# Row maxima three periods ahead of the scores instead of five, and tile 0's rows of maxima moved by two queues inside the projections

## The chip, the cores and the metric

The kernel runs on the eight cores of one Trainium2 chip. Each batch element has four cores: two with the role HIGH (window attention) and two with the role LOW (global attention over pooled keys). The time is device microseconds of the slowest core; the LOW cores set it, since the HIGH cores are done after about 580 us. Shown times are medians over runs, and one further execution is profiled.

Engines are named PE (TensorE matmul; PEld is its weight load), DVE (VectorE), ACT (ScalarE), POOL (GpSimd) and SP (SyncE, which here issues DMAs). L1161 is line 1161 of the kernel before.

## The reference, cut to what matters

Layer 0 adds to `x` the output of an attention block on the group-normalised `x`. Half of its twelve heads attend inside 2x2 windows (`_hifi`); the other six attend from all 9216 pixels to 2304 averaged pixels (`_lofi`), which is the part that the change touches:

```python
q = (x.reshape(Bx, N, C) @ Wl_q).reshape(Bx, N, L_HEADS, HEAD_DIM).transpose(0, 2, 1, 3)
xp = x.reshape(Bx, Hx // WS, WS, Wx // WS, WS, C).mean(axis=(2, 4))
kv = (xp.reshape(Bx, M, C) @ Wl_kv).reshape(Bx, M, 2, L_HEADS, HEAD_DIM)
...
attn = jnp.einsum('bhnd,bhmd->bhnm', q, k) * SCALE
attn = jax.nn.softmax(attn, axis=-1)
out = jnp.einsum('bhnm,bhmd->bhnd', attn, v)
```

The softmax needs the largest score of each pixel's row. Layer 1 is a displaced depthwise convolution; it follows and is not touched.

## The kernel before, in words

A LOW core runs, one block after the other: group statistics, `low_projections` (q, k and v of all six heads, with the maxima of tile 0), `global_attention`, the output projection and the convolution. Between blocks all engines meet.

`global_attention` works on 36 tiles (6 heads by 6 chunks of 1536 pixels). A tile has 18 key blocks of 128, taken as nine pairs. In each pair PE does the weighing of the pair two before (L1172, probabilities times v), then six score matmuls (L1161) with max units set between them. ACT turns each score bank into probabilities by an exponential (L1237); there are three score banks. POOL adds the two key blocks of a pair with an accumulating DMA (the join, L1285) and adds that to the running sum of the tile (L1300). At pair 5 PE folds the previous tile's sum (L1180), for which POOL's last add must be done.

The scores come out with the row's maximum already subtracted: q's ring (`q_ring`, four slots, one for each tile in flight) holds, besides 96 rows of q, two rows (96 and 97) with the negative maxima as a coarse and a fine part, against two constant rows in `k_ring`. So the first score of a tile has to wait until these two rows of its slot have landed (`m_in`, L1156).

The maxima of a tile are found ahead, during the tile before: 45 max units of PE (L1148: plain scores without the subtraction), each read by DVE as a maximum (L1363). Five units make a period, and a pair normally carries one period. `max_units` (L1050) says which units are due at which pair: `MAX_FIRST` is the one period done before the first score, and each pair of the run named in `EXTRA_AT` (counted over all tiles, pair 0 of tile 0 being 0) carries two periods, so each such pair brings the maxima one period further ahead. When the last unit of a tile has been read, DVE makes the two rows (`split_max`, L1365 to L1378) in `max_split`, and SP's `move_max` (L1082) stores `max_split` in four DMAs (L1087) in HBM, waits for them, and loads the rows into the ring with one DMA (L1092). PE's next max units use the bank in which DVE turns the maxima, so they wait for L1378.

SP's order in a tile t is: load q for tile t + 3 (once the scores of tile t - 1 are done), in the second tile of a head the next head's keys and values, in tiles 32 and 33 an early part of the attention output, then `move_max(t + 1)`, then the save of tile t - 1's output.

For tile 0 the maxima are found in `low_projections`, and DVE makes the rows there (`split_max0`, ending at L889); `move_max(0)` at the start of `global_attention` moves them. Five max units of tile 1 (L1148) stand before the first score on PE.

```python
    EXTRA_AT = (3, 12, 21, 30)
...
            n = PAIRS * t + pair
            first = MAX_FIRST + PERIOD * (n + sum(at < n for at in EXTRA_AT))
            return range(min(first, MAX_UNITS), min(first + PERIOD * (2 if n in EXTRA_AT else 1), MAX_UNITS))
```

Of the kernel before, what the change touches and what calls it, by code (L numbers as in the profile page):

```python
# [548 lines left out]
def low_projections(nc, roles, x, x_ring, wh, wl, mean_rstd, q_dram, k_dram, v_dram, q_ring, k_ring, v_ring, max_split, step_value):  # L549
# [3 lines left out]
    H, D, PIX = q_dram.shape[1], q_dram.shape[2], q_dram.shape[3]  # L553
# [14 lines left out]
    QB = TOK // LANES  # L568
# [37 lines left out]
    with ExitStack() as ctx:  # L606
# [3 lines left out]
        def sem(name):  # L610
            return ctx.enter_context(nc.semaphore(name))
# [15 lines left out]
        summed, ph_done, pl_done = sem("pool_summed"), sem("ph_done"), sem("pl_done")  # L627
        unit_done, act_evac, dve_evac = sem("lunit_done"), sem("lact_evac"), sem("ldve_evac")
        q_saved, kv_saved = sem("q_saved"), sem("kv_saved")
        shift_set, rows_set, v0_in = sem("shift_set"), sem("rows_set"), sem("v0_in")  # L630
        q0_in, k0_in, max0_filled, max0_read, split0 = sem("q0_in"), sem("k0_in"), sem("max0_filled"), sem("max0_read"), sem("split0")
        block = ctx.enter_context(nc.Block())

        @block.sync
        def _(sp):
            def load_x(s):
                if s >= 2:

                    sp.wait_ge(xn_done, CT * (s - 1))
                for ct in range(CT):  # L640
                    sp.dma_start(x_ring[:, s % 2, ct, :], x[ct * LANES:(ct + 1) * LANES, s * TOK:(s + 1) * TOK]).then_inc(x_loaded[s % 2], 16)

            def save_q(s, mt):

                sp.wait_ge(dve_evac, lows_through(unit_no(s, ("q", mt, QN - 1))))
                if s < FIRST and mt == 0:
                    for row, part in ((0, 0), (D, 0), (2 * D, 1)):
                        sp.dma_start(q_ring[row:row + D, s, :], q_st[0:D, 0, part, :]).then_inc(q0_in, 16)
                for part in range(2):
                    dst = q_dram[part, mt * HPM:(mt + 1) * HPM, :, s * TOK:(s + 1) * TOK].rearrange("h d n -> (h d) n")  # L650
                    sp.dma_start(dst, q_st[:, mt, part, :]).then_inc(q_saved, 16)

            def save_kv(s):

                sp.wait_ge(dve_evac, lows_through(unit_no(s, KV_UNITS[0])))
                if s > 0:
                    sp.wait_ge(k0_in, 48 * s)
                for row, part in ((0, 0), (D, 1), (2 * D, 0)):
                    sp.dma_start(k_ring[row:row + D, 0, s * WIN:(s + 1) * WIN], k_st[0:D, s % 2, 0, part, :]).then_inc(k0_in, 16)
                for mt in range(MT):  # L660
                    sp.wait_ge(dve_evac, lows_through(unit_no(s, KV_UNITS[mt])))
                    for part in range(2):
                        dst = k_dram[part, mt * HPM:(mt + 1) * HPM, :, s * WIN:(s + 1) * WIN].rearrange("h d n -> (h d) n")
                        sp.dma_start(dst, k_st[:, s % 2, mt, part, :]).then_inc(kv_saved, 16)

                sp.wait_ge(act_evac, unit_no(s, KV_UNITS[-1]) + 1)
                sp.dma_start(v_ring[:, 0, s * WT * D:(s + 1) * WT * D].rearrange("p (w d) -> p w d", d=D),
                             v_st[:, s % 2, :, 0:D]).then_inc(v0_in, 16)
                for w in range(WT):
                    at = (s * WT + w) * D  # L670
                    sp.dma_start(v_dram[:, :, at:at + D].rearrange("h p d -> p h d"),
                                 v_st[:, s % 2, w, :].rearrange("p (h d) -> p h d", d=D)).then_inc(kv_saved, 16)

            with sp.If(roles["sync"] == LOW):
                load_x(1)
                for s in range(CHUNKS):
                    if s + 2 < CHUNKS:
                        load_x(s + 2)
                    if s == CHUNKS - 1:
                        save_kv(s)  # L680
                    for mt in range(MT):
                        save_q(s, mt)
                    if s < CHUNKS - 1:
                        save_kv(s)

                sp.wait_ge(q0_in, 48 * FIRST)
                sp.wait_ge(k0_in, 48 * CHUNKS)
                sp.wait_ge(v0_in, 16 * CHUNKS)
                sp.wait_ge(q_saved, 16 * 2 * MT * CHUNKS)
                sp.wait_ge(kv_saved, 16 * KV_LOADS * CHUNKS)  # L690
# [57 lines left out]
        def _(act):  # L748
# [51 lines left out]
            with act.If(roles["scalar"] == LOW):  # L800
                for ct in range(CT):
                    high_part(0, ct)
                for s in range(CHUNKS):
                    for n in range(UNITS):
                        if n == pooled_at(s):
                            pooled_high(s)
                        if n in HIGH_BEHIND and s + 1 < CHUNKS:
                            what, ct = HIGH_BEHIND[n]
                            if what == "x":
                                normalise(s + 1, ct)  # L810
                            else:
                                high_part(s + 1, ct)
                        move(s, n)

        @block.gpsimd
        def _(pool):
# [22 lines left out]
        def _(dve):  # L839
# [39 lines left out]
            def split_max0():  # L879

                dve.wait_ge(max0_read, PAIRS0 * CHUNKS)
                dve.wait_ge(split0, 1)
                nc.vector.tensor_reduce(tile0[:, 0:QB], part0[:, :, :], AX.X, ALU.max).then_inc(split0, 1)
                dve.wait_ge(split0, 2)
                nc.vector.transpose(rows0[:, :], tile0[:, :]).then_inc(split0, 1)
                dve.wait_ge(split0, 3)
                nc.vector.tensor_scalar(max_split[:, 0, :], rows0[:, :], -1.0 / step_value, None, ALU.mult).then_inc(split0, 1)
                dve.wait_ge(split0, 4)
                nc.vector.scalar_tensor_tensor(max_split[:, 1, :], rows0[:, :], -1.0 / step_value, max_split[:, 0, :],  # L889
                                               ALU.mult, ALU.subtract).then_inc(split0, 1)  # L890
                dve.wait_ge(split0, 5)

            with dve.If(roles["vector"] == LOW):
                nc.vector.memset(tile0[:, :], 0.0).then_inc(split0, 1)
# [20 lines left out]
def global_attention(nc, roles, q_dram, k_dram, v_dram, m_dram, att_dram, att_early, q_ring, k_ring, v_ring, max_split, step_value):  # L915
# [40 lines left out]
    MAXU = QB // QB_PATTERN * PERIOD * len(PATTERN)  # L956
    MAX_UNITS = MAXU * (TILES - 1)
    MAX_FIRST = PERIOD
    EXTRA_AT = (3, 12, 21, 30)
    assert MAXU == PERIOD * PAIRS  # L960
    MAX_AT = {0: 1, 2: 2, 4: 1, 5: 1}

# [10 lines left out]
    with ExitStack() as ctx:  # L973
# [3 lines left out]
        def sem(name):  # L977
            return ctx.enter_context(nc.semaphore(name))
# [81 lines left out]
        def _(sp):  # L1060
# [20 lines left out]

            def move_max(t):  # L1082

                if t > 0:
                    sp.wait_ge(m_ready, t)
                for i in range(4):
                    sp.dma_start(m_dram[t, :, :, i, :], max_split[32 * i:32 * i + QB, :, :]).then_inc(m_saved, 16)  # L1087
                sp.wait_ge(m_saved, 64 * (t + 1))
                if t > 0:

                    sp.wait_ge(m_in, 16 * t)
                sp.dma_start(q_ring[3 * D:3 * D + 2, t % SLOTS, :].rearrange("s (c i r) -> s c i r", i=4, r=32), m_dram[t].rearrange("c s i r -> s c i r")).then_inc(m_in, 16)  # L1092

            def save_o(t):
# [3 lines left out]
                sp.dma_start(att_dram[h * D:(h + 1) * D, at:at + QT].rearrange("d (q n) -> q d n", q=4), o_norm[:, :]).then_inc(o_saved, 16)  # L1098

            with sp.If(roles["sync"] == LOW):  # L1100
                move_max(0)
                for t in range(TILES):
                    if t > 0:
                        if t + SLOTS - 1 < TILES:
                            load_q(t + SLOTS - 1)
                    c = t - (TILES - CHUNKS) - 2
                    if 0 <= c < EARLY:

                        sp.wait_ge(o_saved, 16 * (TILES - CHUNKS + c + 1))
                        sp.dma_start(att_early[:, c, :, :], att_dram[:, c * QT:(c + 1) * QT].rearrange("(t p) n -> p t n", p=att_early.shape[0])).then_inc(early_in, 16)  # L1110
                    if t % CHUNKS == 1 and t // CHUNKS + 1 < HEADS:
                        load_kv(t // CHUNKS + 1)
                    if t + 1 < TILES:
                        move_max(t + 1)
                    if t > 0:
                        save_o(t - 1)
                save_o(TILES - 1)

                sp.wait_ge(o_saved, 16 * TILES)

                sp.wait_ge(early_in, 16 * EARLY)

        @block.tensor
        def _(pe):
# [27 lines left out]
            def scores(t, u):  # L1152
                n = unit_turn(t, u)
                if u == 0:

                    pe.wait_ge(m_in, 16 * (t + 1))  # L1156
                if n >= SCORE_BANKS:

                    pe.wait_ge(drained, n - SCORE_BANKS + 1)
# [167 lines left out]
        def _(dve):  # L1327
# [37 lines left out]
            def split_max(t):  # L1365
# [4 lines left out]
                dve.wait_ge(dve_step, SMALL * (t - 1) + 2)  # L1370
                nc.vector.transpose(max_rows[:, :], tile_max[:, :]).then_inc(dve_step, 1)
                dve.wait_ge(dve_step, SMALL * (t - 1) + 3)
                if t > 0:

                    dve.wait_ge(m_saved, 64 * t)
                nc.vector.tensor_scalar(max_split[:, 0, :], max_rows[:, :], -1.0 / STEP, None, ALU.mult).then_inc(dve_step, 1)
                dve.wait_ge(dve_step, SMALL * (t - 1) + 4)
                nc.vector.scalar_tensor_tensor(max_split[:, 1, :], max_rows[:, :], -1.0 / STEP, max_split[:, 0, :],  # L1378
# [443 lines left out]
```

## Time and profile before

| what | value |
|---|---|
| median of 3 runs | 1763.3 us (1761.94 to 1765.47) |
| profiled execution, its time | 1762.14 us |
| its span on the slowest core (core 6) | 1760.2 us |
| spans of the other LOW cores | 1754.4, 1757.1, 1757.2 us |
| mean granted clock of the LOW cores | 0.974 to 0.977 |
| PE, DVE, POOL, ACT busy | 90%, 82%, 79%, 67% of the span |
| first score to end of the last | about 222 to 1644 us |

The span is from the first to the last instruction of the slowest core; the execution's own time is 1.9 us longer. Busy time is a share of the whole span, in which stages with different limits lie beside each other, so the argument goes by windows and by the instructions in order of time. In a window's row the numbers are the stretch in us, its length, the busy time of each engine with its number of instructions, the granted clock of PE as a share of full speed, the busy share of the 16 DMA engines, and GB/s. In a timeline row an SPq entry is the issuing of a DMA; its landing is later. What stands in brackets is the idle time of the engine before the instruction and what ended it.

### The profile page before, as it was taken

To read this page: it belongs to the slowest core of one execution; us is meant where nothing else is said; L and a number is where in the kernel's file an instruction comes from. 1 tells how busy PE (TensorE), PEld (TensorE's weight loads), DVE (VectorE), ACT (ScalarE), POOL (GpSimd) and SP (SyncE) were. 2 spreads that over 40 slices of the span, in tenths; PEclk is the share of its full clock that TensorE was granted. 3 is DMA by queue.
4 is the path that set the end of the run, shared out by engine and by line. 5 is a ranking of instruction groups with operands and counts; after the bars stand their busy time and mean duration, and the time that the engine had idled before them with its cause. 6 is when DMAs were issued, how large, how long until landed. Compare 5 with 4: busy or idle time off the path is not lost. (4 is left out here: it accounts for less than half of the span.)

```text
span 1760.2 us, 28640 instructions; the slowest of 8 cores (578.9 to 1760.2 us)
## 1 busy us (share of the span) xinstructions
PE 1586.5 (90%) x10806; PEld 628.2 (36%) x10806; DVE 1441.0 (82%) x2129; ACT 1182.3 (67%) x2226; POOL 1392.8 (79%) x702
## 2 busy tenths in 40 slices
PE   0199799999999999999999999999999999998568
PEld 0055432333333333333333333333333333332248
DVE  7678787998889889888888988889889888970194
ACT  1288365777777777777777777777777777767442
POOL 3156246889998999999999899999899999889430
PEclk9999898999999999999999999999999999999778
DMA  9656357989999999999999999999999999999486
GB/s 288 242 155 206 87 119 161 185 180 191 198 198 204 199 200 198 197 199 201 202 198 199 207 197 194 200 201 204 199 202 203 195 196 199 207 200 191 100 238 148
DMA packets 113291, 338.43 MB, mean 192 GB/s; under 512 B 51226, under 2 KB 58746, under 8 KB 112026
## 3 DMA queue, kind: packets, MB, share of 16 engines
q0 software_dynamic: 45936, 250.89, 71.9%
q1 hardware_dynamic: 66986, 84.74, 16.7%
q8 instruction: 88, 1.44, 0.3%
q10 hardware_dynamic: 224, 0.88, 0.1%
q14 instruction: 57, 0.47, 0.1%
HBM read 57.80 MB, written 25.88 MB: 48 GB/s over the span
## 5 line engine op out<-in xcount | busy, mean ns | idle before, releaser
L1363 DVE TENSOR_REDUCE part_max<-max_ps 128x1 f32<-128x512 f32 x1575 | 1149.9, 789 | 146.0 <-PE max_ps L1148 145.8
L1237 ACT ACTIVATE probs<-score_ps 128x512 f32<-128x512 f32 x1944 | 1001.4, 607 | 336.8 <-PE score_ps L1161 329.0
L1300 POOL TENSOR_TENSOR prob_sum<-prob_sum,probs 128x1536 f32<-128x1536 f32 x247 | 999.4, 4046 | 6.3 <-DMA probs<-probs 6.1
L1161 PE MATMUL score_ps<-q_ring,k_ring 98*128 98x512 f16 x1944 | 648.8, 384 | 17.8 <-DMA q_ring<-maxima 6.2
L1148 PE MATMUL max_ps<-k_ring,q_ring 96*128 96x512 f16 (+1 forms) x2100 | 619.8, 360 | 18.7 <-DVE max_split L1378 7.3
L1172 PE MATMUL out_ps<-probs,v_ring 128*32 128x384 f32 x5184 | 488.1, 494 | 0.0
L1285 POOL DMA_DIRECT2D probs<-probs x319 | 421.2, 1336 | 84.3 <-PE out_ps L1172 73.6
L1161 PEld LDWEIGHTS score_ps<-q_ring,k_ring 98*128 98x128 f16 x1944 | 187.2, 97 | 512.3 <-ACT probs L1237 324.1
L1148 PEld LDWEIGHTS max_ps<-k_ring,q_ring 96*128 96x128 f16 x2100 | 201.5, 97 | 187.6 <-DVE max_split L1378 23.5
L1172 PEld LDWEIGHTS out_ps<-probs,v_ring 128*32 128x32 f32 x5184 | 135.8, 109 | 217.9 <-issue 145.0
L1300 POOL TENSOR_TENSOR prob_sum<-probs 128x1536 f32<-128x1536 f32 x36 | 126.4, 3511 | 49.2 <-issue 45.7
L1308 POOL TENSOR_TENSOR o_norm<-out_sb,recip 128x384 f32<-128x384 f32 x36 | 58.4, 1621 | 13.0 <-DVE recip L1348 13.0
L724 PE MATMUL lring_ps<-lxh,wh 128*96 128x512 f16 x108 | 42.0, 389 | 20.1 <-ACT lxh L791 16.3
L1337 DVE STREAM_TRANSPOSE sum_t<-sum_sb 128x384 f32<-128x384 f32 x36 | 20.4, 567 | 44.7 <-ACT sum_sb L1252 33.6
L261 PE MATMUL g_ps<-mean_sq,to_g 128*32 128x2 f32 x6 | 0.4, 191 | 61.7 <-DVE mean_sq L216 61.7
L1252 ACT ACTIVATE sum_sb<-score_ps 128x384 f32<-128x384 f32 x35 | 17.2, 490 | 56.1 <-PE score_ps L1180 56.1
L829 POOL TENSOR_TENSOR pool<-pool,lxn 128x384 f32<-128x384 f32 x30 | 49.5, 1649 | 2.4
L829 POOL TENSOR_TENSOR pool<-lxn 128x384 f32<-128x384 f32 x15 | 14.9, 996 | 45.5 <-DVE pl L858 45.5
L853 DVE TENSOR_TENSOR lxl<-lxn,lxh 128x1536 f16<-128x1536 f32 x18 | 35.3, 1967 | 16.2 <-ACT lxh L791 16.2
L724 PE MATMUL lring_ps<-lxl,wh 128*96 128x512 f16 x108 | 41.9, 388 | 0.0
L724 PE MATMUL lring_ps<-lxh,wl 128*96 128x512 f16 x108 | 41.8, 387 | 0.0
L1510 PE MATMUL proj_ps<-ah,pwh 96*96 96x384 f16 x48 | 19.0, 397 | 25.0 <-POOL al L1493 18.4
(153 smaller groups left out, 850.9 us busy)
## 6 DMA issues: line engine op xcount, KB each, us to landing
probs<-probs POOLq DMA_DIRECT2D x319, 768.0 KB, 8.3
x_ring<-x SPq DMA_DIRECT2D x18, 768.0 KB, 7.3
pieces<-x SPq DMA_DIRECT2D x8, 1536.0 KB, 24.0
q_ring<-q_parts SPq DMA_DIRECT2D x96, 96.0 KB, 6.2
q_parts<-q_st SPq DMA_DIRECT2D x24, 288.0 KB, 3.2
attention_out<-o_norm SPq DMA_DIRECT2D x36, 192.0 KB
att_late<-attention_out SPq DMA_DIRECT2D x4, 1152.0 KB, 19.5
xb<-x_mine SPq DMA_DIRECT2D x6, 576.0 KB, 21.4
```

The costliest lines, as they stand in the source:

```text
L724: last = nc.tensor.matmul(ring_ps[0:M, bank, 0:width], (wh, wl)[a][:, ct, col + mt * M:col + (mt + 1) * M], moving, start=m == 0, stop=m = ...
L829: nc.gpsimd.tensor_tensor(pool4[:, ct, :], first, view[:, i], ALU.add).then_inc(summed, 1)
L853: nc.vector.tensor_tensor(xl[:, s % 2, ct, :], xn[:, ct, :], xh[:, s % 2, ct, :], ALU.subtract).then_inc(xl_done, 1)
L1148: last = nc.tensor.matmul(max_ps[:, b, to:to + n], q_ring[0:3 * D, t % SLOTS, qb * LANES:(qb + 1) * LANES], k_ring[0:3 * D, t // CHUNKS % ...
L1161: nc.tensor.matmul(score_ps[:, n % SCORE_BANKS, :], k_ring[0:3 * D + 2, t // CHUNKS % 2, kb * LANES:(kb + 1) * LANES], q_ring[0:3 * D + 2, ...
L1172: last = nc.tensor.matmul(out_ps[quarter * D:(quarter + 1) * D, 0:QUARTER], v_ring[:, t // CHUNKS % 2, kb * D:(kb + 1) * D], slot(t, kb)[: ...
L1237: nc.scalar.activation(probs[:, kb % RING, at:at + BANK], score_ps[:, n % SCORE_BANKS, :], ACT.Exp, scale=SCALE).then_inc(drained, 1)
L1285: pool.dma_start(slot(t, 2 * pair), slot(t, 2 * pair + 1), accum_op=ALU.add).then_inc(paired[turn % 3], 16)
L1300: nc.gpsimd.tensor_tensor(whole, first, slot(t, 2 * pair), ALU.add).then_inc(adds_done, 1)
L1308: nc.gpsimd.tensor_tensor(o_norm[:, :], out_sb[:, t % 2, :], recip[:, :], ALU.mult).then_inc(o_ready, 1)
L1337: nc.vector.transpose(sum_t[:, :, :].rearrange("p a b -> p (a b)"), sum_sb[:, :]).then_inc(inv_step, 1)
L1363: nc.vector.tensor_reduce(out, src, AX.X, ALU.max).then_inc(last_read if ends_tile(g) else max_read, 1)
```

## The change

The maxima keep two of the four doubled pairs, so from pair 21 on they run three periods ahead of the scores and not five. In the tiles of the run this means that the last max unit of a tile falls into pair 5 of the tile before, where it fell into pair 3 (from tile 4 on).

Tile 0's rows no longer go through HBM. At the end of `low_projections`, once DVE's split has ended, SP issues four DMAs for the coarse part and ACT four for the fine part, straight from `max_split` to rows 96 and 97 of slot 0; SP waits for all eight (a new semaphore, `m0_in`) before the block ends. `move_max(0)` is gone, PE's first score waits for no maxima of its own, and the counts of the semaphores that `move_max` and `split_max` wait on are one tile lower.

```diff
+        def rows_to_ring(engine, i, part):
+            engine.dma_start(q_ring[3 * D + part:3 * D + part + 1, 0, :].rearrange("s (c i r) -> s c i r", i=4, r=32)[:, :, i, :],
+                             max_split[32 * i:32 * i + QB, part, :]).then_inc(m0_in, 16)
...
+                sp.wait_ge(split0, 5)
+                for i in range(4):
+                    rows_to_ring(sp, i, 0)
+                sp.wait_ge(m0_in, 16 * 8)
                 sp.wait_ge(q0_in, 48 * FIRST)
...
+                act.wait_ge(split0, 5)
+                for i in range(4):
+                    rows_to_ring(act, i, 1)
...
                                                ALU.mult, ALU.subtract).then_inc(split0, 1)
-                dve.wait_ge(split0, 5)
...
-    EXTRA_AT = (3, 12, 21, 30)
+    EXTRA_AT = (3, 12)
...
             def move_max(t):
-                if t > 0:
-                    sp.wait_ge(m_ready, t)
+                sp.wait_ge(m_ready, t)
                 for i in range(4):
                     sp.dma_start(m_dram[t, :, :, i, :], max_split[32 * i:32 * i + QB, :, :]).then_inc(m_saved, 16)
-                sp.wait_ge(m_saved, 64 * (t + 1))
-                if t > 0:
-                    sp.wait_ge(m_in, 16 * t)
+                sp.wait_ge(m_saved, 64 * t)
+                if t > 1:
+                    sp.wait_ge(m_in, 16 * (t - 1))
...
             with sp.If(roles["sync"] == LOW):
-                move_max(0)
                 for t in range(TILES):
...
                 if u == 0:
-                    pe.wait_ge(m_in, 16 * (t + 1))
+                    if t > 0:
+                        pe.wait_ge(m_in, 16 * t)
...
-                if t > 0:
-                    dve.wait_ge(m_saved, 64 * t)
+                if t > 1:
+                    dve.wait_ge(m_saved, 64 * (t - 1))
```

## Rows read from the trace of the kernel before

**Rows 1.** The page: engines, and DMA queue 0.
```profile
PE 1586.5 (90%) x10806; PEld 628.2 (36%) x10806; DVE 1441.0 (82%) x2129; ACT 1182.3 (67%) x2226; POOL 1392.8 (79%) x702
...
q0 software_dynamic: 45936, 250.89, 71.9%
```

**Rows 2.** Windows of pairs and of tile 30; columns in the first row.
```profile
core 6: us, PE busy (x) PEld busy (x) DVE busy (x) ACT busy (x) POOL busy (x), PEclk, DMA share, GB/s
646.81:651.98 5.17, 4.95 (x41) 1.69 (x37) 4.51 (x10) 3.15 (x6) 4.61 (x4) 1.00 0.99 201
656.15:660.29 4.14, 4.14 (x34) 1.57 (x30) 3.67 (x6) 3.04 (x6) 4.14 (x3) 1.00 1.04 209
330.98:338.35 7.37, 7.37 (x61) 2.83 (x59) 7.07 (x11) 4.73 (x9) 2.61 (x2) 1.00 0.86 176
301.15:305.48 4.33, 4.31 (x32) 1.42 (x29) 4.15 (x9) 3.15 (x6) 3.93 (x2) 1.00 0.79 159
1593.80:1597.67 3.87, 3.35 (x24) 0.92 (x22) 0.00 (x0) 3.05 (x7) 3.87 (x3) 1.00 1.06 216
1405.39:1444.04 38.65, 38.33 (x271) 13.82 (x267) 34.63 (x53) 28.68 (x57) 36.34 (x19) 1.00 0.97 198
```

**Rows 3.** Timeline at the start: start us, us, engine, line, tiles, [idle before].
```profile
212.45 0.19 DVE L889 SCALAR_TENSOR_TENSOR max_split<-rows,max_split 128x32 f16<-128x32 f32 x1
...
216.04 3.41 SPq L1087 DMA_DIRECT2D maxima<-max_split  x4
...
216.16 2.74 PE L1148 MATMUL max_ps<-k_ring,q_ring 96*128 96x512 f16 x6 [5.69 <-PEq L606]
...
220.56 0.25 SPq L1092 DMA_DIRECT2D q_ring<-maxima  x1
...
222.25 0.58 PE L1161 MATMUL score_ps<-q_ring,k_ring 98*128 98x512 f16 x1 [3.36 <-DMA q_ring<-maxima]
```

**Rows 4.** Timeline of tile 0's end: the chain of tile 1's maxima.
```profile
256.54 0.19 DVE L1378 SCALAR_TENSOR_TENSOR max_split<-max_ps,max_split 128x32 f16<-128x32 f32 x1
...
262.62 0.24 SPq L1092 DMA_DIRECT2D q_ring<-maxima  x1
...
267.10 0.39 PE L1161 MATMUL score_ps<-q_ring,k_ring 98*128 98x512 f16 x1 [2.83 <-DMA q_ring<-maxima]
```

**Rows 5.** Window of tile 1's first pair.
```profile
267.10:272.86 5.76, 5.76 (x30) 1.94 (x30) 3.85 (x5) 3.26 (x6) 2.11 (x1) 0.70 1.00 235
```

**Rows 6.** Timeline of tile 1: the chain of tile 2's maxima.
```profile
301.96 0.19 DVE L1378 SCALAR_TENSOR_TENSOR max_split<-max_ps,max_split 128x32 f16<-128x32 f32 x1
...
308.45 0.25 SPq L1092 DMA_DIRECT2D q_ring<-maxima  x1
...
313.76 0.39 PE L1161 MATMUL score_ps<-q_ring,k_ring 98*128 98x512 f16 x1
```

**Rows 7.** Timelines of tiles 30, 27 and 10: the same chain.
```profile
1423.29 0.19 DVE L1378 SCALAR_TENSOR_TENSOR max_split<-max_ps,max_split 128x32 f16<-128x32 f32 x1
...
1431.92 0.25 SPq L1092 DMA_DIRECT2D q_ring<-maxima  x1
...
1307.33 0.19 DVE L1378 SCALAR_TENSOR_TENSOR max_split<-max_ps,max_split 128x32 f16<-128x32 f32 x1
...
1317.40 0.25 SPq L1092 DMA_DIRECT2D q_ring<-maxima  x1
...
1328.08 0.39 PE L1161 MATMUL score_ps<-q_ring,k_ring 98*128 98x512 f16 x1
...
647.81 0.19 DVE L1378 SCALAR_TENSOR_TENSOR max_split<-max_ps,max_split 128x32 f16<-128x32 f32 x1
...
659.08 0.25 SPq L1092 DMA_DIRECT2D q_ring<-maxima  x1
```

**Rows 8.** Timeline of tile 34: the fold that waited for POOL.
```profile
1586.41 1.51 PE L1180 MATMUL score_ps<-prob_sum,ones 128*32 128x384 f32 x8 [2.62 <-POOL prob_sum L1300]
```

**Rows 9.** Waits: engine, line, waited for: us, times, longest.
```profile
PE score_ps L1161 <- DMA q_ring<-maxima: 6.2, 2, 3.4
```

More of the change, by code:

```diff
@@ L629, in low_projections @@
         q_saved, kv_saved = sem("q_saved"), sem("kv_saved")
+        m0_in = sem("m0_in")
         shift_set, rows_set, v0_in = sem("shift_set"), sem("rows_set"), sem("v0_in")
```

## The prediction

> **What bounds the kernel now.** I read the page first: the four cores that do global attention set the time, and there PE is busy 90% of the span, DVE 82%, POOL 79%, and POOL's DMA queue alone takes 71.9% of the 16 DMA engines [rows 1]. So I asked next what one tile costs, by windows that run from the first score matmul of a pair to that of the next. An ordinary tile takes 38.65 us, an ordinary pair 4.14 us, in which PE, POOL and the DMA engines (share 0.97 over the tile, mostly POOL's joins) are all near full [rows 2]. PE is the clock of it: it issues scores, weighing and maxima in one order, and what makes PE wait at a tile's first score is paid in full. What the row maxima need before that score is a chain: DVE's last split instruction (L1378), four issues of SP (L1087), their landing in HBM, one more issue (L1092), its landing in q's ring, the score. I read that chain tile by tile in the order of time.
>
> The profiled execution took 1762.1 us (span 1760.2), 1.2 under the median of the three runs, 1763.3. My sum is made on the former.
>
> **Edit 1, two doubled pairs go.** Pairs 21 and 30 of the whole run (pair 3 of tiles 2 and 3) carry ten max units, and took 7.37 us, one like the other (tile 2's is shown), against 4.14 for a pair without [rows 2]: 2 x 3.23 = 6.46 us less. The ten units come back at the end: pairs 4 and 5 of tile 34, which had none, now have five each. A pair without maxima takes 3.87 us there, so two of them cost at most 2 x 0.27 = 0.54 us, and the first ends in a PE wait of 2.62 us for POOL's last add at the fold [rows 8], so I take 0.2. Sum: -6.3.
>
> **Edit 2, tile 0's rows.** Before: the last split ends at 212.64, the block ends when its stores have landed, the next one starts at 216.04; SP issues four moves of rows in 3.41 us, their landing releases L1092 at 220.56 (1.11 us behind the last issue), and the first score starts at 222.25, 1.69 us after that [rows 3]. After: SP and ACT each issue four transfers once the split ends. Nothing is queued behind them on ACT; on SP there are only the new wait for the eight landings and the end of the block, for which all engines wait. Unknown is one issue: between 0.25 us (L1092) and 0.85 (3.41/4). At 0.85 the last is issued at 216.05 and lands at 217.2; PE, which still has its five max units to do (2.74 us), reaches the score at 219.9 plus the few tenths that a block's end takes: -2. At 0.25 they land before the block could end anyway, PE starts at 216.16 as before, score at 218.9: -3.3. On the other side, DVE's reads of the five units now fall beside the first scores; if PE waits for DVE there, I allow all of it and 1 us more: +1. I take -2, ends -3.3 and +1.
>
> **Edit 3, the split moves from pair 3's end to pair 5's end.** PE's first max units behind it wait for the split. At pair 4 this lies beside the fold, whose pair is long anyway (5.17 [rows 2]); at pair 6 no fold hides it. Tile 1 shows the price: there, before the change, tile 2's split already sits at that place, and that pair (301.15 to 305.48) took 4.33 us against an ordinary 4.14 [rows 2, 6]. 0.19 x 32 tiles = +6.1, ends 0 and twice that.
>
> **Edit 4, the chain has less room.** In ordinary tiles the split ended 20.56 us before the score that needs it (1307.52 to 1328.08 [rows 7]). Two pairs less, 5.17 + 4.14 [rows 2], leave 11.2 us; tile 2, with that schedule already, shows 11.61 (302.15 to 313.76 [rows 6]). I take 11.4. Split to L1092 took 8.44 us at the best of the three tiles shown, 9.88 at the middle one and 11.08 at the worst [rows 7]; in the first tiles, with the joins less dense, 5.9 and 6.3 [rows 4, 6]. Landing in the ring is seen only where PE waited for it: 1.69 us with the queues empty [rows 3], 4.48 beside the joins [rows 4]. So the chain takes from 8.44 + 1.69 = 10.1 to 11.08 + 4.48 = 15.6 us, middle 12.85, against 11.4: it comes from 1.3 early to 4.2 late, in the middle 1.45 late. Behind that score everything on PE waits, and ACT, DVE and POOL behind PE. But the wait also lets the joins drain: the next tile's chain then meets emptier queues and shortens about as much (in the longer tiles 0 and 1 (44.9 and 46.7 us by their first scores [rows 3, 4, 6]) it took 5.9 and 6.3 to L1092). So about half of it stays: 0.72 us a tile, x 32 = +23. Ends: 0, and the full 4.2 halved, 2.1 x 32 = 67.
>
> **Edit 5, what a long wait does to PE's clock.** Tile 1's first score waited 2.83 us for this same transfer [rows 4], and its pair took 5.76 us at a granted clock of 0.70, that is partly at 1.2 GHz, against 4.14 at 1.00 [rows 5, 2]: 1.62 us on top of the wait. I expect this where other loads disturb the chain: keys and values in four tiles, the early attention output in two. 6 x 1.62 = +9.7, ends 0 and 32 x 1.62.
>
> **Edit 6, what waits replace.** A late wait of PE for POOL at a fold, 2.62 us in tile 34 [rows 8], goes when PE is later at the boundary before: -2.6, ends 0 and twice that. Removed DVE waits at the end of the projections and moved SP waits for earlier landings have no one behind them: those landings are a tile old. SP's queue behind move_max holds only the save of the previous output, wanted a tile later: 0.
>
> Sum: -6.3 - 2 + 6.1 + 23 + 9.7 - 2.6 = +27.9; 1762.1 + 27.9 = 1790.0, and 1791 on the median's scale. I write 1790.
>
> **Rivals.**
> *The chain still fits.* Not slower: at pairs 6 to 8 the DMA engines could be thinner than at pairs 4 to 7, or the chain takes what it took in tiles 1 and 2, and lands before the score. Then edits 4 to 6 are nothing: -6.3 - 2 + (0 to 6.1), that is 1755 (the split hidden too) to 1761. It decides where split to landing stays under 11.4 us. For it: tile 2, with exactly this schedule, did not wait. Against it: the DMA share in tile 1 at that place was 0.79, in an ordinary tile 0.97 [rows 2], and 8.4 to 11.1 us are gone before L1092 is even issued. The Trainium skill has a rule for it (DMA: Bandwidth & Descriptors, section "Queues, rings and completion order"): each DMA engine serves the queue rows with work in turn, packet by packet. By it alone SP's small transfers would not queue behind POOL's whole backlog, the chain would not grow with the joins, and this rival's time would come out. The trace agrees only in part: the chain did grow from the first tiles to the later ones. Chance 0.18.
> *Every wait costs the clock as well.* Each of 32 tiles waits 1.45 and then pays 1.62: +98 in place of 23 + 9.7, about 1855. For it: the one wait of 2.83 us in rows 4 and 5, and the Trainium skill (TensorE: Matmul & The Clock Gate, "What's actually happening") calls the throttled clock the default that activity releases; against it: PE works up to the wait, and the wait is mostly shorter. Chance 0.08.
> *The waits only take the place of others.* Short waits of 0.2 to 0.3 us a tile, which let POOL catch up, net to nothing (32 x 0.25 = 8, against -6 from edits 1, 2, 3 and 6): 1760 to 1767. For it: DMA and POOL run at their limit. Against it: the one long wait for POOL that rows show is 2.62 us [rows 8]. Chance 0.08.
> *The start does not gain* (eight transfers late, DVE in the way) moves any of these by up to 3 us and is in the ranges.
>
> **How the numbers follow.** My forecast, waits at many tile boundaries, has 0.66; alone it spans 1767 to 1830. With the other cases, and no more than 2 in 10 left out, the range is 1756 to 1830. A measurement of this kernel tells 0.2% (3.5 us) from no change. Faster by more: 0.18 (the first rival). Within: 0.08. Slower: 0.66 + 0.08 = 0.74.
>
> **What would show it.** Right: "PE score_ps <- DMA q_ring<-maxima", 6.2 us in 2 waits before [rows 9], at some 20 waits or more, their sum tens of us; tiles of 39 to 42 us; L1092 issued 0 to 3 us before the tile's first score; a few more stretches below 1.00 clock, just behind such waits; pair 3 of tiles 2 and 3 at about 4.14; the pair behind the split at about 4.33; the first score about 2 us sooner. Wrong: tiles at 38.65 to 38.85 with no wait for maxima, and L1092 issued 5 us or more ahead; then the chain is shorter at its new place than at the old, and the time is below 1760.

## The result, and the profile after

The changed kernel takes 1795.75 us, the median of four runs (1781.85 to 1803.18); the kernel before 1763.3. Now and then an execution of any kernel here is some per cent longer, with a lower clock on one die, and such runs are left out of every median and ratio below. The ratio of the runs is 1.0175, with a 95% interval of 1.0145 to 1.0206: slower by 1.5 to 2.1%. The forecast was 1790 in a range of 1756 to 1830. The profiled execution of the changed kernel took 1781.85, the fastest of its four, 19.7 more than the profiled one of before (1762.14); the sums below are made on these two.

On the page of the changed kernel (the span, the engines with their share of it, POOL's queue, one group of section 5) nearly nothing moved:

```profile
span 1780.1 us, 28640 instructions; the slowest of 8 cores (580.7 to 1780.1 us)
...
PE 1587.2 (89%) x10806; PEld 630.7 (35%) x10806; DVE 1443.1 (81%) x2129; ACT 1182.1 (66%) x2226; POOL 1394.6 (78%) x702
...
q0 software_dynamic: 45936, 250.89, 71.0%
...
L1173 PE MATMUL score_ps<-q_ring,k_ring 98*128 98x512 f16 x1944 | 651.5, 385 | 39.5 <-DMA q_ring<-maxima 29.0
```

PE's busy time is 0.7 us more than in [rows 1], in the same number of matmuls: what a lower clock adds to it in some places (below), other places give back. In sum the lost time is idle time, and the last line says in front of what: the score matmul (L1173, before L1161) waits for the row maxima. The waits of the changed kernel (engine, line, waited for: us, times, longest):

```profile
PE score_ps L1173 <- DMA q_ring<-maxima: 29.0, 13, 3.0
```

In [rows 9] it was 6.2 us in 2 waits, at the first scores of tiles 0 and 1. Tile 0's is gone, tile 1's is still there, and the other twelve, 26.2 us, are new. The windows of the changed kernel show where it lies (a tile with a wait; its last pair; the pair after that; pair 4 and pair 6 of the next tile; pair 3 of tile 2, doubled before; a tile without a wait; the columns are those of [rows 2]). A pair's window ends at the next pair's first score, so the fold, which PE does ahead of pair 5's scores, lies in pair 4's window:

```profile
core 6: us, PE busy (x) PEld busy (x) DVE busy (x) ACT busy (x) POOL busy (x), PEclk, DMA share, GB/s
589.35:630.31 40.96, 38.40 (x270) 13.84 (x267) 34.80 (x53) 28.68 (x57) 38.65 (x22) 1.00 0.95 194
623.86:630.31 6.45, 4.21 (x33) 1.57 (x30) 4.32 (x7) 3.05 (x6) 6.45 (x6) 1.00 0.88 179
630.31:636.13 5.82, 5.82 (x29) 1.94 (x29) 3.81 (x5) 3.26 (x6) 3.71 (x2) 0.71 0.90 179
648.88:653.67 4.79, 4.79 (x42) 1.84 (x38) 3.84 (x6) 3.04 (x6) 1.86 (x3) 1.00 0.91 186
657.84:662.37 4.53, 4.31 (x33) 1.43 (x29) 4.32 (x10) 3.15 (x6) 4.14 (x2) 1.00 0.75 152
320.75:324.89 4.14, 4.14 (x33) 1.47 (x29) 3.67 (x6) 3.04 (x6) 4.14 (x3) 1.00 0.99 201
870.25:908.91 38.66, 38.34 (x270) 13.84 (x267) 34.63 (x53) 28.68 (x57) 36.41 (x19) 1.00 0.97 197
```

A tile without a wait takes what it took in [rows 2]. One with a wait loses 2.3 us in its last pair (6.45 against 4.14; PE works only 4.21 of it), and the next pair may lose 1.68 more at a granted clock of 0.71, that is, partly at 1.2 GHz, the lower of the clock's two levels. Two chains of the changed kernel show who waits and who doesn't. This is the timeline at the end of the waiting tile (DVE's split, four issues of SP, the issue into q's ring, the score):

```profile
616.21 0.19 DVE L1390 SCALAR_TENSOR_TENSOR max_split<-max_ps,max_split 128x32 f16<-128x32 f32 x1
...
616.42 4.68 SPq L1099 DMA_DIRECT2D maxima<-max_split  x4
...
625.71 0.25 SPq L1104 DMA_DIRECT2D q_ring<-maxima  x1
...
630.31 0.51 PE L1173 MATMUL score_ps<-q_ring,k_ring 98*128 98x512 f16 x1 [2.24 <-DMA q_ring<-maxima]
```

and this the timeline one tile later:

```profile
658.85 0.19 DVE L1390 SCALAR_TENSOR_TENSOR max_split<-max_ps,max_split 128x32 f16<-128x32 f32 x1
...
659.06 4.41 SPq L1099 DMA_DIRECT2D maxima<-max_split  x4
...
664.67 0.25 SPq L1104 DMA_DIRECT2D q_ring<-maxima  x1
...
670.64 0.39 PE L1173 MATMUL score_ps<-q_ring,k_ring 98*128 98x512 f16 x1
```

From the split's end (616.40) to the score at which PE was ready (630.31 - 2.24 = 628.07) there were 11.67 us; the chain took 13.91, 9.31 of them to L1104. One tile later the room is the same (659.04 to 670.64: 11.60), but L1104 comes after 5.63 us, and nobody waits. The windows from split to L1104 of both, and from split to score of the tile without a wait shown last above, give the DMA engines' load:

```profile
616.40:625.71 9.31, 9.26 (x62) 3.58 (x63) 9.28 (x15) 7.23 (x15) 9.12 (x6) 1.00 0.96 192
...
659.04:664.67 5.63, 5.58 (x35) 2.17 (x36) 5.59 (x10) 4.25 (x9) 5.44 (x4) 1.00 0.80 159
...
858.64:870.25 11.61, 11.55 (x82) 4.26 (x83) 11.58 (x19) 8.93 (x18) 11.61 (x7) 1.00 1.00 201
```

Behind a wait the share is 0.80, and the chain short. On this core twelve of the thirteen waits were followed by a tile without one. That the emptier queues shorten the chain is argued from the share; no run varied it alone. And the share alone decides nothing: in the last row, at 1.00, the chain did fit. The rows do not show how much was to spare. Tiles 15 to 18 and 20 to 23, in the middle of the run, end without a wait in the same way.

At the start (timeline of the changed kernel; before: [rows 3]):

```profile
210.63 0.19 DVE L903 SCALAR_TENSOR_TENSOR max_split<-rows,max_split 128x32 f16<-128x32 f32 x1
210.85 3.31 SPq L637 DMA_DIRECT2D q_ring<-max_split  x4
210.86 3.87 ACTq L637 DMA_DIRECT2D q_ring<-max_split  x4
...
216.49 2.73 PE L1159 MATMUL max_ps<-k_ring,q_ring 96*128 96x512 f16 x6 [7.84 <-PEq L606]
...
219.02 0.63 PE L1173 MATMUL score_ps<-q_ring,k_ring 98*128 98x512 f16 x1
```

Split's end to first score is 8.20 us (210.82 to 219.02), against 9.61 in [rows 3] (212.64 to 222.25): 1.4 us saved. The score comes 3.2 us sooner, but 1.8 of that is a split that ended earlier in this execution.

The ledger of the two executions, by first scores of tiles: start -3.2, tile 0 +2.2, tile 1 -4.8, tiles 2 and 3 -2.4, tiles 4 to 32 +27.5, tiles 33 to 35 -0.6, after the last score +1.1, in sum +19.8. In tiles 4 to 32 PE's ten waits for maxima add up to 21.5 us and the four slower pairs behind such waits to 6.7, in sum 28.2. That covers the 27.5; what is left over, 0.7, went the other way.

### The profile page after: what moved, and what is told of

It is laid out like the page before. It is cut to its first block and busy times, and to the rows that moved or that the text cites. A ratio compares the mean times of both kernels' runs of the same rounds, so it can differ in the third digit from the quotient of the medians.

```text
span 1780.1 us, 28640 instructions; the slowest of 8 cores (580.7 to 1780.1 us)
## 1 busy us (share of the span) xinstructions
PE 1587.2 (89%) x10806; PEld 630.7 (35%) x10806; DVE 1443.1 (81%) x2129; ACT 1182.1 (66%) x2226; POOL 1394.6 (78%) x702
## 5 line engine op out<-in xcount | busy, mean ns | idle before, releaser
L1312 POOL TENSOR_TENSOR prob_sum<-prob_sum,probs 128x1536 f32<-128x1536 f32 x247 | 977.1, 3956 | 3.9 <-DMA probs<-probs 3.6
L1173 PE MATMUL score_ps<-q_ring,k_ring 98*128 98x512 f16 x1944 | 651.5, 385 | 39.5 <-DMA q_ring<-maxima 29.0
L1297 POOL DMA_DIRECT2D probs<-probs x319 | 380.9, 1197 | 121.8 <-PE out_ps L1184 96.4
L1173 PEld LDWEIGHTS score_ps<-q_ring,k_ring 98*128 98x128 f16 x1944 | 188.6, 98 | 532.2 <-ACT probs L1249 318.6
L1320 POOL TENSOR_TENSOR o_norm<-out_sb,recip 128x384 f32<-128x384 f32 x36 | 54.7, 1518 | 13.3 <-DVE recip L1360 13.3
L205 DVE BATCH_NORM_STATS2 gn_stats<-pieces 128x6 f32<-128x512 f32 x54 | 32.8, 678 | 10.4 <-DMA pieces<-x 10.3
## 6 DMA issues: line engine op xcount, KB each, us to landing
att_late<-attention_out SPq DMA_DIRECT2D x4, 1152.0 KB, 19.8
```

What stands on the lines that cost most here:

```text
L205: nc.vector.bn_stats(stats[:, ct, at:at + 6], pieces[:, n % BUFS, i * STAT:(i + 1) * STAT])\
L1173: nc.tensor.matmul(score_ps[:, n % SCORE_BANKS, :], k_ring[0:3 * D + 2, t // CHUNKS % 2, kb * LANES:(kb + 1) * LANES], q_ring[0:3 * D + 2, ...
L1297: pool.dma_start(slot(t, 2 * pair), slot(t, 2 * pair + 1), accum_op=ALU.add).then_inc(paired[turn % 3], 16)
L1312: nc.gpsimd.tensor_tensor(whole, first, slot(t, 2 * pair), ALU.add).then_inc(adds_done, 1)
L1320: nc.gpsimd.tensor_tensor(o_norm[:, :], out_sb[:, t % 2, :], recip[:, :], ALU.mult).then_inc(o_ready, 1)
```

## The experiments

The theory: the chain from split to score has 11.6 us of room at three periods and does not always fit (A). The rivals: tile 0's new rows are at fault (B); the split's new place costs PE by itself, whether or not the rows are late (C); a wait passes with any lead, so that fewer periods cost no more (D). Expectations stand as they were written before the runs. In the edits, "..." marks what is left out.

**The rows alone** (`e1`): the changed kernel with the five periods of before.

```diff
-    EXTRA_AT = (3, 12)
+    EXTRA_AT = (3, 12, 21, 30)
```

> The change without its shorter lead: tile 0's rows go by two queues, and all four doubled pairs stay (EXTRA_AT = (3, 12, 21, 30)). Theory A (the time is lost because the chain split, store, load has 11.6 us of room and takes 9.5 to 14): the later tiles run as before, 38.65 us, PE's waits for maxima stay at one after tile 0, and the time is that of before less 1 to 3 us for the start: 1761 to 1764, ratio 0.998 to 1.000. Theory B (the loss comes from the rows' new way, the two queues and the later end of the projections' block, or from what follows from it): ratio as of the whole change, about 1.015.

Measured: 1765.0 us, ratio to before 1.0001 (0.9981 to 1.0021). The waits and an ordinary tile of it:

```profile
PE score_ps L1173 <- DMA q_ring<-maxima: 2.8, 1, 2.8
```
```profile
1407.05:1445.70 38.65, 38.33 (x270) 13.81 (x266) 34.63 (x53) 28.68 (x57) 36.41 (x19) 1.00 0.98 198
```

One wait is left, tile 1's; the other of the two in [rows 9] was tile 0's first score. B falls: the new rows cost nothing, and gain nothing, that this interval of 0.2% can tell.

**The lead alone** (`e2`): the kernel before with three periods, its old rows kept.

```diff
-    EXTRA_AT = (3, 12, 21, 30)
+    EXTRA_AT = (3, 12)
```

> The kernel before with the shorter lead alone (EXTRA_AT = (3, 12)). Theory A: 12 to 20 waits for maxima on each core, tiles of 40 to 42 us among tiles of 38.66, ratio 1.01 to 1.02, 1 to 3 us over the whole change. Theory B: ratio near 1.000, or under it by the two doubled pairs (0.997).

Measured: 1792.54 and 1793.41 us, beside 1765.4 for before (about 1.016). Two runs give no interval. Its waits:

```profile
PE score_ps L1161 <- DMA q_ring<-maxima: 35.1, 15, 4.2
```

The lead alone brings about the whole loss: as many waits as the full change or a few more (12 to 16 on each of the four cores), and about as much time.

**Four periods** (`e3`): the changed kernel with one doubled pair more, pair 3 of tile 2.

```diff
-    EXTRA_AT = (3, 12)
+    EXTRA_AT = (3, 12, 21)
```

> The change with three doubled pairs (EXTRA_AT = (3, 12, 21)): the split falls into pair 4 of the tile before, where the chain has one pair more, 4.17 us: about 15.8 us. Theory A: the chain of 9.5 to 14 us fits nearly always, 0 to 4 waits for maxima behind tile 0, and one doubled pair (3.2 us) is saved against rows alone: ratio 0.995 to 1.000. Theory B: about 1.015, as with the whole change.

Measured: 1753.47 us, ratio 0.9931 (0.9906 to 0.9956), faster than both kernels. Its waits, for maxima and for POOL's sum at the fold; its windows of an ordinary tile, of pair 4 and of pair 5; and the timeline of the chain:

```profile
PE score_ps L1192 <- POOL prob_sum L1312: 11.4, 11, 2.3
PE score_ps L1173 <- DMA q_ring<-maxima: 2.8, 1, 2.8
```
```profile
1397.04:1435.31 38.27, 38.17 (x271) 13.87 (x267) 34.80 (x53) 28.58 (x57) 36.05 (x19) 1.00 0.98 198
1413.93:1418.72 4.79, 4.79 (x41) 1.83 (x38) 4.18 (x8) 3.04 (x6) 4.75 (x4) 1.00 0.97 197
...
1418.72:1422.89 4.17, 4.17 (x33) 1.39 (x29) 4.02 (x8) 3.43 (x7) 2.00 (x2) 1.00 1.05 211
```
```profile
1419.09 0.19 DVE L1390 SCALAR_TENSOR_TENSOR max_split<-max_ps,max_split 128x32 f16<-128x32 f32 x1
...
1429.19 0.25 SPq L1104 DMA_DIRECT2D q_ring<-maxima  x1
...
1435.31 0.39 PE L1173 MATMUL score_ps<-q_ring,k_ring 98*128 98x512 f16 x1
```

The room is now 16.03 us (1419.28 to 1435.31). L1104 is issued 9.91 us after the split, later than in the waiting chain of the changed kernel, and still 6.12 us remain: no wait. One period of lead, 4.4 us, settles it. The tile is also 0.38 us shorter than in [rows 2], through the split's place: ahead of the fold it made pair 4 5.17 us long [rows 2], two pairs later it makes pair 6 4.53, but right behind the fold the pair with the split takes 4.17, and pair 4 is left with 4.79. Not all of that reaches the total: PE's waits for POOL's sum at the fold, 5.6 us in the kernel before, are 11.4 here.

**Rows made a tile earlier** (`e4`): the split, its stores and the load stay where the change put them, but from tile 2 on (the expectation says 3) a tile's scores use the maxima made for the tile before. So the scores' inputs differ, while the work per tile is the same.

```diff
-                    sp.wait_ge(m_in, 16 * (t - 1))
-                sp.dma_start(q_ring[3 * D:3 * D + 2, t % SLOTS, :]
...
+                    sp.wait_ge(m_in, 16 * t)
+                for slot_of in ((1, 2) if t == 1 else (t + 1,)):
+                    sp.dma_start(q_ring[3 * D:3 * D + 2, slot_of % SLOTS, :]
...
-                        pe.wait_ge(m_in, 16 * t)
+                        pe.wait_ge(m_in, 16 * max(t, 2))
```

> The change with every DMA, split and pair where it is, but from tile 3 on the rows that a tile's scores use are those made a tile earlier (each move goes into the next tile's slot), so that the maxima subtracted belong to another tile and the first score waits for a landing a tile old. Theory A: waits for maxima only after tile 0, tiles of 38.66 us, no pairs of 5.8 us at a lower clock, and the time is under that of before by the two doubled pairs and the start: 1752 to 1760, ratio 0.994 to 0.999. A rival within it (C, the split at pair 6, DVE's work beside the turns or POOL sets the longer tiles, and the wait only shows it): tiles of 39 to 42 us stay, ratio 1.01 or more.

Measured: 1757.0 us, ratio 0.9945 (0.9927 to 0.9963). Its waits, and a tile of it at the place of the waiting tile above:

```profile
PE score_ps L1175 <- DMA q_ring<-maxima: 2.7, 1, 2.7
```
```profile
587.40:626.06 38.66, 38.33 (x270) 13.84 (x267) 34.63 (x53) 28.68 (x57) 36.81 (x19) 1.00 0.98 200
```

With the split where it is, its stores, its load and the joins in place, every later wait is gone and the tile is back at 38.66. No pair behind a tile boundary after tile 1 ran at the lower clock. C falls. The changed kernel less this one is 38.8 us by their medians, measured beside different runs of before (by ratios 0.023 x 1764 = 41): the price of the waits, with the clock that follows them. What is left, 0.9945, or 10 us less than before, is the rest of the change with no wait in it.

**Four periods, doubled pairs sooner** (`e5`, `e6`): four periods from an earlier tile on.

```diff
-    EXTRA_AT = (3, 12)
+    EXTRA_AT = (2, 5, 12)
```

> Four periods ahead as in the kernel with EXTRA_AT = (3, 12, 21), but with the three doubled pairs at 2, 5 and 12, so that tile 1's maxima are split at pair 5 of tile 0 and not at pair 6. Theory A (room against chain): tile 1's chain of 10.3 us then has 11.6 us, the wait of 2.8 us at its first score goes and with it the 1.6 us at the lower clock: 1 to 5 us under that kernel, ratio 0.990 to 0.993 against before. If the start of tile 1 is set by something else (DVE in the doubled pairs): no difference, 0.993.

```diff
-    EXTRA_AT = (3, 12)
+    EXTRA_AT = (1, 4, 7)
```

> The same with the three doubled pairs at 1, 4 and 7, all in tile 0, where POOL and the DMA engines still wait for PE. Theory A: tile 1's split is at pair 5, tile 2's at pair 4; no wait for maxima at tiles 1 and 2; ratio 0.989 to 0.993. Against it: three doubled pairs so close, in each of which DVE is the slower, may let PE wait and its clock fall more often: 0.993 to 0.996.

Measured: 1746.1 us, ratio 0.991 (0.9893 to 0.9928), and 1745.4, ratio 0.9911 (0.9892 to 0.9929). Both beat both kernels, and neither can be told from the other, nor by its interval from the four periods above. With all three doubled pairs in tile 0, its windows (tile 0 and tile 1 of `e6`) show what the one form gains and the other gives back:

```profile
218.57:271.23 52.66, 47.55 (x264) 16.13 (x262) 46.33 (x67) 29.59 (x54) 19.44 (x11) 0.87 0.49 100
271.23:309.49 38.26, 38.16 (x270) 13.88 (x267) 34.79 (x53) 28.57 (x57) 35.08 (x18) 1.00 1.02 213
```

Tile 1 takes 38.26 from the start and does not wait. Tile 0 is long, with a clock of 0.87: two of its doubled pairs take 9.00 us, partly at the lower clock, where 7.37 is the time at 1.00.

**Two periods** (`e7`): one period less than the change.

```diff
-    EXTRA_AT = (3, 12)
+    EXTRA_AT = (3,)
```

> The change with one doubled pair (EXTRA_AT = (3,)): the split falls into pair 6 of the tile before, and the chain has about 7.4 us of room. Theory A: even the short chain of 9.5 us is 2.1 us late, so every tile waits 2 us or more and none of the waits can take turns: 34 waits, tiles of 40.8 to 42.5 us, 1835 to 1890 us, ratio 1.04 to 1.07. Theory D (waits and free queues settle at about the same loss whatever the room): ratio 1.015 to 1.025.

Measured: 1856.5 us, ratio 1.0532 (1.051 to 1.0554). Its waits; its windows of a tile, and of a pair behind a wait; and the timeline of that tile's chain:

```profile
PE score_ps L1173 <- DMA q_ring<-maxima: 89.8, 35, 8.3
```
```profile
1446.03:1487.15 41.12, 38.73 (x266) 13.76 (x267) 34.71 (x52) 28.62 (x57) 36.48 (x20) 1.00 0.91 185
515.70:522.74 7.04, 7.04 (x30) 2.16 (x30) 3.99 (x5) 3.26 (x6) 3.79 (x2) 0.57 0.89 183
```
```profile
1477.02 0.19 DVE L1390 SCALAR_TENSOR_TENSOR max_split<-max_ps,max_split 128x32 f16<-128x32 f32 x1
...
1483.03 0.25 SPq L1104 DMA_DIRECT2D q_ring<-maxima  x1
...
1487.15 0.39 PE L1173 MATMUL score_ps<-q_ring,k_ring 98*128 98x512 f16 x1 [2.04 <-DMA q_ring<-maxima]
```

Every tile waits now, 2.6 us in the mean (89.8/35), and the loss triples: D falls. The chain takes 9.94 us (1477.21 to 1487.15) against 7.90 of room. With a wait in every tile, and a DMA share of 0.91, it is this short chain in most of them (24 of the waits behind tile 1 are 2.0 to 2.2 us), and still too long.

**Four periods with the old rows** (`e8`): the kernel before with one doubled pair less.

```diff
-    EXTRA_AT = (3, 12, 21, 30)
+    EXTRA_AT = (3, 12, 21)
```

> The kernel before with three doubled pairs (EXTRA_AT = (3, 12, 21)) and tile 0's rows still by way of HBM in the attention block. If the gain of four periods is the split's place (behind pair 4 the fold hides it, 38.26 us a tile against 38.65) and one doubled pair less: 0.993 to 0.995, the same as with the new rows within 0.2%. If the new rows had a part in it: 0.996 or more.

Measured: 1753.01 us, ratio 0.9968 (0.993 to 1.0006). The interval, widened by one run of eight at 1773.99, cannot part it from before or from `e3`, nor the two branches of the expectation. Its median is that of `e3` (1753.47) within 0.5 us, but the runs of before beside it were faster (1761.9, against 1765.4 beside `e3`). So what tile 0's new rows are worth stays unmeasured; the trace's 1.4 us is all that speaks for them.

## Why the prediction was right, and where it was not

**What bounds it, and the chain (edit 4).** Right, and shown: the room was taken as 11.4 us and measures 11.6; the chain was taken as 10.1 to 15.6, and takes 13.9 to L1173 in the waiting tile shown. "About half of it stays" was argued with the drained queue, and the two chains above show just that: a wait, then a tile with a short chain. It took the form of alternation in many tiles rather than a small wait in each, so the sign "some 20 waits or more" missed: there are 13. So did "L1092 issued 0 to 3 us before the score": in the changed kernel its successor, L1104, is issued 3 to 6 us before nearly every first score. Predicted +23 from this wait; the twelve waits behind tile 1, none of which the kernel before had, come to 29.0 - 2.8 = 26.2 us on the slowest core, and on the other three that do global attention to 17.0 to 19.4, in ten waits each. The experiments with the lead alone, with rows a tile earlier, with four and with two periods each agree.

**The clock behind a wait (edit 5).** The size came out by luck, the place did not. Predicted were six places of 1.62 us, at loads of keys and values and at the early attention output. Six of the thirteen waits were followed by a pair at a lower clock, +1.62 or 1.68 in five, +3.19 in tile 34: 11.5 us in sum, against +9.7. But on the other three cores the same sum is 3.3 to 8.2 us, and only tile 34's stands at a place that was named, behind the early output. Behind the loads of keys and values the first scores of tiles 14, 20 and 26 did wait, on all four cores, and the clock stayed at 1.00 each time. Nor does the length of the wait alone settle it; two starts of tiles in the timeline of the changed kernel:

```profile
711.57 0.39 PE L1173 MATMUL score_ps<-q_ring,k_ring 98*128 98x512 f16 x1 [2.19 <-DMA q_ring<-maxima]
...
1222.52 0.39 PE L1173 MATMUL score_ps<-q_ring,k_ring 98*128 98x512 f16 x1 [2.99 <-DMA q_ring<-maxima]
```

and the windows of the first 4.14 us behind each:

```profile
711.57:715.71 4.14, 4.14 (x12) 1.46 (x12) 3.00 (x4) 2.66 (x5) 3.75 (x2) 0.60 0.82 166
...
1222.52:1226.66 4.14, 4.14 (x28) 1.47 (x29) 3.49 (x5) 3.04 (x6) 2.97 (x1) 1.00 1.07 211
```

The shorter wait was followed by 0.60 and 12 matmuls, the longer by 1.00 and 28. What decides is open; no run here varied it alone.

**The split's place (edit 3).** Missed: +6.1 predicted, nothing in the runs. The step held that at pair 4 the fold hides the split, and priced only what it costs at pair 6. The price there was too small (4.53, not 4.33), as tile 0's pair with a split in the kernel before (255.52 to 260.06) could have told: it took 4.53. The larger fault is that nothing had been hidden before: pair 4 falls from 5.17 [rows 2] to 4.79 once the split is gone. -0.38 and +0.39 cancel, 32 times over. The 5.17 in the rows was read as the fold's length, though it was fold and split; pair 4 of tile 2 of the kernel before, where the split comes a pair later, took 4.79 (333.89 to 338.67). The fold does hide the split that comes right behind it, as the 4.17 of four periods shows.

**The doubled pairs (edit 1).** As predicted for tile 2: 7.37 us became 4.14. The row that stands for it in [rows 2], 330.98 to 338.35, is not that pair, though: it starts 4.5 us into it and ends in the next. The pair's own window, in the kernel before, has the same length, so the -6.3 stands, but PE works only 5.96 us of it:

```profile
326.51:333.89 7.38, 5.96 (x40) 2.03 (x36) 6.91 (x11) 3.58 (x6) 6.21 (x3) 1.00 1.02 208
```

Not in the sum was that such a pair has a price in clock of its own, which varies: tile 1's, the same in both kernels, took 10.14 us at a clock of 0.71 in before and 7.37 at 1.00 in after. Its windows, before and after:

```profile
281.46:291.60 10.14, 8.72 (x39) 2.42 (x36) 7.50 (x11) 3.58 (x6) 4.91 (x3) 0.71 0.54 108
...
278.86:286.23 7.37, 5.95 (x40) 1.93 (x36) 6.90 (x11) 3.58 (x6) 4.89 (x3) 1.00 0.74 149
```

With the first pair's 1.62 (clock 0.70 [rows 5] in before, 1.00 in after) this makes 4.4 of the 4.8 us by which tile 1 got shorter. Nothing in the change that these rows show would tie it to that, and on two other cores of the changed kernel the same pair took 10.14 again.

**Tile 0's rows (edit 2).** Direction and size as far as the profile shows (-1.4 against -2): an issue costs 0.83 us on SP (3.31/4) and 0.97 on ACT (3.87/4), near the upper price of the step, 0.85, and above it. The first score came at 219.0, where 219.9 was written, with 1.8 us of an earlier split in it; measured from the split the step was 0.6 too hopeful. No ratio could tell it.

**The fold's waits (edit 6).** Right in sign: PE's waits for POOL's sum at the fold fell from 5.6 us in 7 to 1.0 in 2 on the slowest core, by 4.6 where 2.6 was taken, and by 2.0 to 2.5 on the other three. The one of 2.62 [rows 8] is gone. The lines before and after:

```profile
PE score_ps L1180 <- POOL prob_sum L1300: 5.6, 7, 2.6
...
PE score_ps L1192 <- POOL prob_sum L1312: 1.0, 2, 0.7
```

**The sum.** +27.9 predicted, +19.7 in the profiled pair. The 8.2 between them is mostly a balance: the 6.1 of edit 3 did not come and tile 1 was 4.8 shorter, while the waits and the clock behind them brought 5.0 more than edits 4 and 5 had. In the medians it is +32, as the profiled execution was the fastest of four. So the closeness of 1790 to the median is in part luck: errors that cancel, and the spread of the waits from run to run.

**The rivals.** That the chain still fits fell, for the reason given against it. By the rule of the Trainium skill cited there (DMA: Bandwidth & Descriptors, "Queues, rings and completion order"), small transfers take turns with the joins and would not wait for all of them; the trace agrees only in part, since L1104's single transfer took 4.60 us from issue to score in the waiting tile and 1.69 with the queues empty [rows 3]. That every wait costs the clock fell with seven of thirteen waits at 1.00 behind them, and 21 of 33 on the other three cores. That waits only take the place of others fell too: they replaced 4.6 us at folds and added 26.2. (That rival put edits 1, 2, 3 and 6 at -6; they add up to -4.8, which does not change its verdict.)

## What to carry to other kernels

Before a lead is cut, measure two numbers in the steady state: the room left at the new place, and the whole chain to the landing, at its worst and beside the traffic that it will meet. A chain measured in the first tiles, with the DMA engines less busy (a share of 0.79 in tile 1 against 0.97 later [rows 2]), says little. Then look at the settings between: here three periods lose 1.5 to 2.1%, four gain 0.4 to 0.9%, as its lead covers the chain and its split comes where the fold hides it. And when a stage's long pair is given one cause, check which other work lies in its window, or a cost that moves will be counted as new.

## What the runs showed of the hardware

- The same small transfers took quite different times within one kernel. The chain (four issues, a store, a load) took 9.3 us to the last issue in a tile that then waited, and 5.6 one tile later, the same instructions 43 us apart; the DMA share over the two stretches was 0.96 and 0.80.
- The lower clock behind a wait is not a function of the wait alone: 2.19 us was followed by 0.60 and 2.99 by 1.00. In the Trainium skill's words (TensorE: Matmul & The Clock Gate, "What's actually happening") "the default state is throttled, and activity releases the throttle"; the trace agrees in that, from tile 1 on, pairs of the changed kernel's slowest core fell only behind a wait, but seven of thirteen waits left the clock where it was.
- A doubled pair, in which PE is idle part of the time (5.95 of 7.37 us busy in tile 1 after), ran at 7.37, 9.00 and 10.14 us in different places and runs, the last two partly at the lower clock.
